# Joint key and query projections, a value bias added in a copy, weight scaling on GpSimd and a new step order in a fused transformer block

## The diff under test

1. The four KQ steps become one. It has two banks, one for each group of heads, and its matmuls span all 256 columns of x. ScalarE empties one bank and VectorE the other. The key bias comes in through a second row of `slopes` and not in the copy. The weights come in two transfers, one for each group.
2. The value bias of stages A and B is added to the transposed attention output in step W's copy. Step BO is gone, with its buffers.
3. The scaled weights of stage C and the key mask are made on GpSimd, in a step LW at the head of the list, and not on VectorE.
4. Four idle matmuls are ahead of the first transposes, not nine.
5. The list of steps has another order and other banks in all stages.

```diff
-XTA1@0+9 kQA1.1@1+1 xTA0@0+1 CN KQA1.0@2+1 KQA0.1@1 KQA0.0@0 xA1.1@23 cTB@4 XA0.1@10 XA0.0@23 vA@4 KB@0 MA0@3
-XA1.0@24 SA0.1@01 SA0.0@56 MA1@4 PA0.2@0 PA0.3 RA0.1 PA0.0@5 PA0.1 rA0.0 SA1.1@01 DA0.0@5 DA0.1@4 SA1.0@23 BO@5
-WA0@4+1 PA1.2@0 PA1.0@5 OA0@4 PA1.3 NA0 PA1.1 RA1.0 rA1.1 CTC@2 DA1.0@4 XTB0@5 DA1.1@0+1 QB0@5+2 WA1@0 OA1@4+1
...
+LW XTA0@0+4 XTA1@1+1 KQA@01 vA@2 CN CTB@0 XA0.0@31 XA0.1@20 KB@4 XA1.1@31 MA0@0 xA1.0@45 SA0.1@12 SA0.0@67 MA1@1
+PA0.2@2 PA0.3 rA0.1 PA0.0@6 PA0.1 SA1.0@12 rA0.0 DA0.0@6 DA0.1@7 SA1.1@45 wA0@7 OA0@1+1 NA0 PA1.0@4 PA1.1 RA1.0
+PA1.2@5 PA1.3 RA1.1 DA1.0@1 DA1.1@5 XTB0@4 cTC@7 QB0@4 WA1@5 OA1@1+1 NA1 QSB0@54 KC@7 xB0.2@56 xB0.0@12+3 xB0.1@34
...
-                elif name == "KQ":
-                    pe.wait_ge(slopes_loaded, 16)
-                    nc.tensor.matmul(dst[:, 0:P], slopes[:, n * P:(n + 1) * P], slopes[:, (2 + t) * P:(3 + t) * P],
-                                     start=True, stop=False)
-                    pe.wait_ge(early_loaded, 16)
-                    wait_emptied(pe, ("XT", "A", t, 0))
-                    mine = x_pad[:, PAD + t * P:PAD + (t + 1) * P]
-                    nc.tensor.matmul(dst[:, 0:P], w_own[:, n, :], mine, start=False, stop=True)
-                    mm = nc.tensor.matmul(dst[:, P:2 * P], w_own[:, 2 + n, :], mine, start=True, stop=True)
+            def own_projections(step):
+
+                both = [empty_banks(step.key + (n,)) for n in range(2)]
+                pe.wait_ge(slopes_loaded, 16)
+                for n in range(2):
+                    nc.tensor.matmul(both[n][:, 0:LQ], slopes[:, n * P:(n + 1) * P], slopes[:, 2 * P:], start=True,
+                                     stop=False)
...
+                wait_emptied(pe, *[("XT", "A", t, 0) for t in range(QT)])
+                for n in range(2):
+                    pe.wait_ge(early_loaded[n], 16)
+                    nc.tensor.matmul(both[n][:, 0:LQ], w_own[n][:, 0, :], x_pad[:, PAD:], start=False, stop=True)
+                    mm = nc.tensor.matmul(both[n][:, LQ:2 * LQ], w_own[n][:, 1, :], x_pad[:, PAD:], start=True,
+                                          stop=True)
+                    mm.then_inc(act_filled if by_act(step, step.key + (n,)) else dve_filled, 1)
...
-                if name == "BO":
-                    pe.wait_ge(cross_loaded, 16)
-                    pe.wait_ge(bias_cols, 2)
-                    for i in range(2):
-                        mm = nc.tensor.matmul(dst[:, i * D:(i + 1) * D], bvb[:, i, :], wo[:, i, :], start=True,
-                                              stop=True)
...
+                            if name == "W" and s != "C":
+                                dve.wait_ge(cols_loaded, 16)
+                                ins = nc.vector.tensor_scalar(dst, block_of, bv_cols[:, STAGE[s]:STAGE[s] + 1], None,
+                                                              ALU.add)
+                            else:
+                                ins = nc.vector.tensor_copy(dst, block_of)
...
+            def last_weights():
+                pool.wait_ge(cols_loaded, 16)
+                pool.wait_ge(cross_loaded, 16)
+                for i, gain in enumerate((gq_col, gc_col, gc_col)):
+                    nc.gpsimd.tensor_scalar(w_last[:, i, :], w_cross[:, 3 + i, :], gain, None, ALU.mult
+                                            ).then_inc(w_last_made, 1)
...
-                elif name == "BO":
-                    pool.wait_ge(dve_emptied, DVE_AT[step.key] + 1)
+                elif name == "V" and s == "A":
+                    pool.wait_ge(rows_loaded, 16)
                     for tile in range(QT):
                         pool.wait_ge(x_loaded[tile], 16)
-                        residual(tile, "A", x[0], bo2[:, 0, :])
+                        residual(tile, "A", x[0], bob[:, 0, :])
```

More of the change, by code:

```diff
@@ new lines @@
+PA0.2@2 PA0.3 rA0.1 PA0.0@6 PA0.1 SA1.0@12 rA0.0 DA0.0@6 DA0.1@7 SA1.1@45 wA0@7 OA0@1+1 NA0 PA1.0@4 PA1.1 RA1.0
+PA1.2@5 PA1.3 RA1.1 DA1.0@1 DA1.1@5 XTB0@4 cTC@7 QB0@4 WA1@5 OA1@1+1 NA1 QSB0@54 KC@7 xB0.2@56 xB0.0@12+3 xB0.1@34
+XTB1@0 QB1@0+3 xB0.3@12 VB@5 QSB1@30+2 xB0.4@45 xB0.6@67+1 mB0.0@1+1 xB0.5@23 mB0.1@0+1 SB0.1@45+1 xB0.7@01
+SB0.3@67 SB0.0@45 xB1.1@23 SB0.2@67 MB0.2@0 xB1.4@45+1 mB0.3@1 xB1.0@23 SB0.5@67 PB0.0@0 SB0.6@45 xB1.5@67 PB0.1
+RB0.0 xB1.2@23 SB0.4@45 MB1.0@0 XB1.3@67 SB0.7@23 SB1.0@01 XB1.7@45 PB0.2@6 SB1.1@23 XB1.6@74 mB1.1@0 DB0.0@5
@@ new lines @@
+PB0.3 RB0.1 MB1.2@4 SB1.2@23 DB0.1@6 SB1.3@01 SB1.5@45 MB1.3@7 wB0@6 OB0@2 SB1.4@01 NB0 SB1.6@67 PB1.0@3 tB0@0
+PB1.1 rB1.0 UB0.0@0 UB0.1@3 FB0@6 SB1.7@23 DB1.0@0 PB1.2@7 PB1.3 GB0 RB1.1 XTC0@0 DB1.1@7 YB0@0 QC0@2 WB1@7 OB1@0
+NB1 QSC0@27 XC0.0@02 TB1@3+1 xC0.1@67 xC0.7@45+1 UB1.1@3+1 UB1.0@2+1 xC0.3@67 xC0.5@01+3 mC0.0@4 FB1@5 SC0.0@67
+GB1 SC0.1@34+1 xC0.2@01 xC0.4@67+1 XTC1@5+1 VC@2 YB1@5 QC1@0 xC0.6@34+2 PC0.0@5 mC0.1@0+1 qSC1@67 MC0.2@2 SC0.3@01
+xC1.0@34+1 SC0.2@67 mC0.3@2+1 xC1.1@01 SC0.5@34 xC1.4@67 PC0.1 RC0.0 SC0.4@01 XC1.3@34 mC1.0@5+2 SC0.7@67 XC1.2@23
@@ L80 @@
+SC0.6@01+1 XC1.5@45 PC0.2@2 SC1.0@67 XC1.7@34 SC1.1@01 MC1.1@5 PC0.3 RC0.1 xC1.6@34 SC1.2@56 SC1.3@12 MC1.2@0
+PC1.0@7 SC1.4@56 SC1.5@34 MC1.3@1 PC1.1 rC1.0 SC1.6@56 DC0.0@1 SC1.7@34+1 DC0.1@7 DC1.0@2 PC1.2@1 PC1.3 RC1.1
+WC0@2+2 DC1.1@1 OC0@2 WC1@1 OC1@1 NC0 NC1
 """
@@ L94, in __init__ @@
         head = head.rstrip("01")
-        self.name, self.stage = (head, None) if head in ("BO", "CN") else (head[:-1], head[-1])
+        self.name, self.stage = (head, None) if head in ("LW", "CN") else (head[:-1], head[-1])
         self.key = (self.name, self.stage, self.tile, self.index)
@@ L101 @@
 BY_ACT = ("S", "U")
-BY_DVE = ("D", "O", "F", "BO")
+BY_DVE = ("D", "O", "F")
 def splits(step):
@@ L113, in parts_of @@
         return [(step.key + (g,), step.banks[g:g + 1]) for g in range(2)]
-    if step.name == "QS":
+    if step.name in ("QS", "KQ"):
         return [(step.key + (half,), step.banks[half:half + 1]) for half in range(2)]
@@ L128, in by_act @@
     if step.name == "KQ":
-        return (step.index == 0) != step.other
+        return key[-1] == 0
     return splits(step) or step.name == "K"
@@ L223, in one_batch @@
         minushalf, spare = sb("minushalf", [P, 8]), sb("spare", [P, 8])
-        ident, early, marks = sb("ident", [P, P]), sb("early", [P, 4 * P + 8]), sb("marks", [P, 4 * P], BF16)
+        ident, early, marks = sb("ident", [P, P]), sb("early", [P, 4 * P + 6]), sb("marks", [P, 4 * P], BF16)
         early_v, cols = sb("early_v", [P, P]), sb("cols", [P, 11])
-        slopes = sb("slopes", [1, 2 * P + LQ])
+        slopes = sb("slopes", [2, 2 * P + LQ])
         cross, feed = sb("cross", [P, 9 * P]), sb("feed", [P, 2 * FF])
-        w_own = early[:, 0:4 * P].rearrange("p (i n) -> p i n", n=P)
-        q_mask, q_own_col, k_own_col = early[:, 4 * P:4 * P + 2], early[:, 4 * P + 2:4 * P + 6], \
-            early[:, 4 * P + 6:4 * P + 8]
+        early_parts = early[:, 0:2 * P + 6], early[:, 2 * P + 6:]
+        w_own = [part[:, 0:2 * P].rearrange("p (i n) -> p i n", n=P) for part in early_parts]
+        q_mask, q_own_col = early[:, 2 * P:2 * P + 2], early[:, 2 * P + 2:2 * P + 6]
         identb, twice, band, first_band = (marks[:, i * P:(i + 1) * P] for i in range(4))
@@ L256, in one_batch @@
         x_loaded, ident_loaded = sems("x_loaded", QT), sem("ident_loaded")
-        early_loaded, early_v_loaded, cols_loaded = sem("early_loaded"), sem("early_v_loaded"), sem("cols_loaded")
+        early_loaded, early_v_loaded, cols_loaded = sems("early_loaded", 2), sem("early_v_loaded"), sem("cols_loaded")
         cross_b_loaded = sem("cross_b_loaded")
@@ L266, in one_batch @@
         mask_stacked = sem("mask_stacked")
-        half_set, zero_set, pad_set, mparts_set = sem("half_set"), sem("zero_set"), sem("pad_set"), sem("mparts_set")
+        half_set, pad_set, mparts_set = sem("half_set"), sem("pad_set"), sem("mparts_set")
         k_pad_set, idle_set = sem("k_pad_set"), sem("idle_set")
         values_zeroed, values_set = sem("values_zeroed"), sem("values_set")
-        mask_made, bias_cols, bias_made = sem("mask_made"), sem("bias_cols"), sem("bias_made")
+        mask_made = sem("mask_made")
         context_steps, context_power, context_normed = (sem("context_steps"), sem("context_power"),
@@ L323, in copied_blocks, with own_queries @@
                 yield rsb[:, t, :], src[:, 0:P]
+        def own_queries(n, i):
+            return q_own[:, n, :, :, :, :].rearrange("p t h i q -> p (t h) i q")[:, :, i, :]
         def windows(src):
-            return src[:, P:2 * P].rearrange("p (h q) -> p h q", q=BLK)
+            return src[:, LQ:2 * LQ].rearrange("p (w q) -> p w q", q=BLK)
         def group_rows(g, n):
@@ L350, in _ @@
                              ).then_inc(x_loaded[t], 16)
-            sp.dma_start(early[:, :], a["early"]).then_inc(early_loaded, 16)
+            for n in range(2):
+                sp.dma_start(early_parts[n], a[f"early{n}"]).then_inc(early_loaded[n], 16)
```

(97 more changed lines are left out.)

4 lines of the change are left out of this document (removed).

## The computation

```python
# stage A: windowed self-attention (64 keys back, ALiBi slopes)
x = layernorm(x + mha(x, x, bias=slope * (j - i), mask=(j <= i) & (i - j < 64)))
# stage B: cross-attention over the context, then the feed-forward part
x = layernorm(x + mha(x, ctx))
x = layernorm(x + gelu(x @ w1 + b1) @ w2 + b2)
# stage C: a second cross-attention with RMS norms
q, c = rmsnorm(x) @ Wq, rmsnorm(ctx)
out = rmsnorm(x + attention(q, c @ Wk, c @ Wv, mask) @ Wo)
```

## The kernel as it stood

| | before |
|---|---|
| median of 3 runs | 125.27 us (124.9 to 126.59) |
| profiled execution | 124.62 us, span of the slowest core 122.8 us |
| spans of the 8 cores | 113.8 to 122.8 us |
| TensorE matmul busy | 109.1 us (89%) |
| VectorE busy | 76.8 us (63%) |
| ScalarE busy | 68.6 us (56%) |
| GpSimd busy | 39.9 us (32%) |

### One profiled run, no edit

One profiled execution on the slowest core, in us unless ns is written; L12 is line 12 of the kernel. 1 busy time (PEld: TensorE's weight loads), 2 busy tenths in 40 slices (PEclk: granted clock), 3 DMA queues, 4 the chain that ended last, 5 costly groups with the idle time before them and its releaser, 6 DMA issues.

```text
span 122.8 us, 3651 instructions; the slowest of 8 cores (113.8 to 122.8 us)
## 1 busy us (share of the span) xinstructions
PE 109.1 (89%) x1459; PEld 71.7 (58%) x1459; DVE 76.8 (63%) x185; ACT 68.6 (56%) x119; POOL 39.9 (32%) x118
## 2 busy tenths in 40 slices
PE   6979979999999799988999898997999869998950
PEld 2447667777777473533566587663675536765630
DVE  4005305465336767999999742577989878974362
ACT  3223120004644336379999999625796897899400
POOL 8994400004502315722342230303316314241011
PEclk9999999999999999999999999999999999999995
DMA  4799300002489902586000000000000000000001
GB/s 69 128 272 351 102 0 5 0 0 90 166 166 166 180 13 74 187 180 84 3 5 0 5 0 5 0 0 0 5 0 0 5 3 0 5 0 5 5 0 43
DMA packets 6066, 7.14 MB, mean 58 GB/s; under 512 B 721, under 2 KB 5345, under 8 KB 5986
## 3 DMA queue, kind: packets, MB, share of 16 engines
q1 hardware_dynamic: 5728, 6.84, 23.9%
q10 hardware_dynamic: 290, 0.07, 0.3%
q0 software_dynamic: 32, 0.00, 0.0%
HBM read 5.19 MB, written 1.70 MB: 56 GB/s over the span
## 4 chain that ended last, share of the span: by engine, by line
PE 56%; issue 16%; DVE 8%; ACT 7%; POOL 5%; DMA 4%; SPq 1%; POOLq 1%; DVEq 0%
PE ps L515 9%; PE ps L424 7%; PE ps L466 7%; DVE negmax L809 5%; PE ps L453 5%; PE ps L489 5%; DMA early<-in_early_dram 4%; PE ps L583 3%; PE ps L559 2%; PE ps L577 2%; PE ps L644 2%; PE ps L554 2%; PE ps L560 1%; PE ps L596 1%; PE ps L432 1%
## 5 line engine op out<-in xcount | busy, mean ns | idle before, releaser
L809 DVE TENSOR_REDUCE negmax<-ps 128x2 f32<-128x1024 f32 (+1 forms) x40 | 38.1, 1004 | 2.9 <-PE ps L466 2.6
L715 ACT ACTIVATE probs<-ps 128x1024 f32<-128x1024 f32 x36 | 35.2, 1023 | 6.1 <-PE ps L483 4.9
L424 PE MATMUL ps<-idle 128*128 128x512 bf16 x53 | 19.8, 439 | 1.5 <-DVE idle L756 1.0
L515 PE MATMUL ps<-probs,vp 128*32 128x128 f32 (+1 forms) x640 | 19.8, 265 | 0.3 <-ACT probs L715 0.3
L515 PEld LDWEIGHTS ps<-probs,vp 128*32 128x32 f32 x640 | 15.1, 109 | 2.9 <-issue 0.7
L1024 POOL TENSOR_TENSOR rs<-ms,minushalf 128x1 f32<-128x1 f32 x8 | 4.5, 559 | 26.4 <-DVE ms L885 18.1
L809 DVE TENSOR_REDUCE m_own<-ps 128x4 f32<-128x512 f32 (+1 forms) x7 | 5.1, 764 | 8.0 <-PE ps L453 8.0
L424 PEld LDWEIGHTS ps<-idle 128*128 128x128 bf16 x53 | 5.0, 108 | 8.2 <-issue 3.0
L721 ACT CAST qst<-ps 3x256 bf16<-3x256 f32 x22 | 7.9, 360 | 2.2 <-PE ps L596 1.9
L466 PE MATMUL ps<-kstC,qst 64*128 64x512 bf16 x32 | 6.1, 383 | 2.2 <-DVE negmax L809 0.9
L453 PE MATMUL ps<-k_own,q_own 32*128 32x128 f32 x64 | 7.4, 397 | 0.7 <-issue 0.7
(11 more groups left out here) (146 smaller groups left out, 185.3 us busy)
## 6 DMA issues: line engine op xcount, KB each, us to landing
rows<-in_vectors_dram SPq DMA_DIRECT2D x1, 640.0 KB, 9.7
feed<-in_feed_dram SPq DMA_DIRECT2D x1, 512.0 KB, 8.7
sel<-in_c_sel_dram SPq DMA_DIRECT2D x1, 384.0 KB, 7.5
cross<-in_cross_dram SPq DMA_DIRECT2D x1, 384.0 KB, 10.2
k_parts_B<-ks SPq DMA_DIRECT2D x1, 384.0 KB, 2.9
kstB<-k_parts_B SPq DMA_DIRECT2D x2, 192.0 KB
k_parts_C<-ks SPq DMA_DIRECT2D x1, 384.0 KB, 2.9
kstC<-k_parts_C SPq DMA_DIRECT2D x2, 192.0 KB
```

What stands on the lines that cost most here:

```text
L424: nc.tensor.matmul(dst.rearrange("p (a b) -> p a b", b=P), idle[:, :], idle[:, :].rearrange("p (o b) -> p o b", o=1).to_broadcast([P, 4, P ...
L515: mm = nc.tensor.matmul(dst[32 * j:32 * j + 32, at:at + n], vp[i][:, 2 * t + c if s == "A" else c, 4 * quad + j, :], probs[t][:, src:src + ...
L715: ins = nc.scalar.activation(probs[t][:, n * 1024:(n + 1) * 1024].rearrange("p (g n) -> p g n", g=2), src, ACT.Exp, scale=SCALE)
L809: return nc.vector.tensor_reduce(dst, src, AX.X, ALU.max, negate=True)
```

## Measured

The kernel now needs 8.8% less time.

The kernel after takes 114.62 us (median of 4 runs, 114.07 to 116.02) against 125.21 us (124.90 to 126.59). The ratio is 0.912, with a 95% interval of 0.9031 to 0.921. That is 10.6 us less.

A forecast was written before the change was run, and what follows sets the result against it. TensorE's own work was taken to set the early time on the slowest core. Gains of 5.5 to 6 us, less about 1 us given back in other waits, led to a forecast of 120.0 us, range 114.5 to 124.0 us.

The forecast's parts named there:

- the level at which the work was priced: Early work of the slowest core: its matmuls counted at the 1.2 GHz level, 0.43 us per idle matmul of 512 columns.
- a core that keeps the high level, near 113 us: Better case: a core staying at 2.4 GHz ends near 113 us; set aside because the slowest of eight sets the time.
- the joint step: Stage A keys and queries: four steps, 7.5 us, become four matmuls, 3.4 us, slope matmuls mostly in the wait; 3.7 us less.
- the bias product: Leaves TensorE, and the first residual no longer waits for its copy: 1 us estimated for both.
- The prediction's way to a slower kernel: Four idle matmuls keep the level low some 6 us longer, stages B and C lose 2 us: 125.5 us.
- the residual that waited for it: First residual, begun only at 38.78 us, no longer waits for the bias product's copy; within the same 1 us.
- The scaled weights on GpSimd: Weight scaling moved from VectorE to GpSimd: a gain of 0 to 0.5 us.
- Stages B and C: From about 45 us on the same work only reordered: counted as 0, with 3 us either way.
- its 3 us either way: Uncertainty given to the reordered work from about 45 us on, which was itself counted as 0.

## Review

### Why the prediction was right in direction and half of the size

**Main cause.** The kernel went from 125.2 to 114.6 us, and the larger part of that is TensorE's clock between 9 and 27 us, not removed work. Before, seven of eight cores ran most of that stretch at the 1.2 GHz level. Two fell to it behind a wait of 1.2 to 1.3 us for the first weights, four behind one of 0.9 to 1.7 us for the copies of the first keys and queries, and the slowest had not risen by then. After, the joint projections are one unbroken run of matmuls, the value projection and the context transposes stand where the second wait was, and all eight cores are at the 2.4 GHz level from 10 to 12.6 us on. With twelve idle matmuls in those two waits of the old kernel, and nothing removed, it took 117.0 us: 7.9 us of the 10.6. With only the first wait filled it took 122.1 us, as four cores still fell behind the second. With only the second filled it took 116.3 us in a traced execution, in which no core fell, and 121.0 to 121.2 us in three without a trace. With only the value projection and the transposes moved back behind the first maxima in the new kernel, it took 131.0 us. In its traced execution one core stayed at 1.2 GHz from 13 to 37 us and ended 11.8 us later, with 2.2 us of new waits.

The Trainium skill, "TensorE: Matmul & The Clock Gate", Part 1, says that the array runs at half rate by default and that sustained activity releases it. The start of the traces agrees: the first idle matmuls of 512 columns take 0.43 us each, later ones 0.22 us. The middle does not: a core of the old kernel had a granted clock of 0.50 from 16 to 24 us while the profile shows TensorE busy for 4.00 of every 4 us.

**Wrong: the level at which the work was priced.** The prediction read that the slowest core ran at 1.2 GHz, and that a core which did not ended 9 us earlier, and then said that "the early work of the slowest core is priced at the low level", before and after alike. It named "a core that keeps the high level, near 113 us" only as a better case, set aside because the slowest of eight counts. It did not ask what made seven cores run low and one not, nor whether the change took that away for all. This is the step that failed: a change of level was in the sum at nothing, and it is worth 7.9 us. With the level no longer lost, the whole change is worth some 2.4 us (117.0 against 114.6 us; 0.937 and 0.912 of the old kernel measured beside each), where the prediction had 5.2 us. The two kernels are not quite at the same level there: the old one with its waits filled is high by 7 us, the new one from 10 to 12.6 us on. The one core that was high all along says much the same, 113.8 us before and 111.2 us after. How the 2.4 us divide among the joint step, the bias product and the order was not tried.

**Right in size, in part by luck: the joint step.** The prediction took four projections of 1.87 us (7.5 us) down to four matmuls of 0.86 us (3.4 us), with the slope matmuls mostly in the wait for the weights, and so 3.7 us less. On the slowest core the first maxima came 3.9 us earlier (12.39 against 16.25 us), but by other terms. From the first use of the weights the old steps took 7.9 us, in which there were two idle matmuls and a transpose, while the first slope product already lay in the wait; the new ones took 3.3 us, the end of them at the high level. The value projection and the transposes, now ahead of the maxima, gave 0.6 us of that back. On core 3 the maxima came 1.25 us later: its old steps had run at the high level, and its new slope matmuls, 2.0 us at the low one, held the first weight matmul until 7.49 us, where it had begun at 6.11 us.

**Harmless: four idle matmuls.** The prediction's way to a slower kernel was that four idle matmuls instead of nine ahead of the first transposes leave the level low for longer. With nine in the new kernel the time was 114.3 us, no difference that can be told. Seven cores rose by about 6 us, and most of them gained 1 to 2 us; one did not rise there and ended last.

**Small terms.** The bias product and the residual that waited for it were estimated at 1 us. On the slowest core the product had held TensorE for 0.55 us and TensorE had waited 0.18 us for the residual, some 0.7 us together; the residual now starts at 20.37 and not at 38.78 us. The scaled weights on GpSimd were counted as a gain of 0 to 0.5 us. In the trace they are a loss on the slowest core: the split of the stage B keys stood behind a weight transfer until 23.3 us, TensorE waited 2.27 us for those keys, and the clock fell to 0.57 behind that wait as well. With that step put later the split began at 18.8 us, and the time was 113.8 us, the same ratio to the old kernel (0.9117 against 0.912). Stages B and C were counted as 0; the traces show 0.4 us less by the median of the cores and 0.9 us more on the slowest.

**The numbers.** Forecast were 120.0 us and a range of 114.5 to 124.0 us. The forecast lies 0.3 to 0.8 us below its own sum (125.3 less 5.5 to 6, plus 1). The measured 114.62 us is at the very edge of the range, and the saving of 10.6 us is twice the 5.2 us forecast. That the range reached so far is luck: its 3 us either way were meant for the reordered later stages, which moved by less than 1 us, and not for the clock.

### What to carry to other kernels

Where single cores differ by several microseconds in the same stage, find what the early core did differently, and ask whether the change makes all cores do that; here that was worth 7.9 us, and all the rest of the change some 2.4 us. A short wait of TensorE in the first stretch of a kernel can cost far more than its length, so try useful matmuls in it, or idle ones: twelve idle matmuls alone brought 7.9 us here. With eight cores the slowest counts, so a gain that one core misses hardly shows in the time.

### What the runs showed of the hardware

- Once lost, the 2.4 GHz level stayed away for 10 to 17 us in the old kernel, although TensorE was busy nearly without a hole: on core 3 the clock was 0.50 from 16 to 24 us at 4.00 of every 4 us busy. With the wait put back into the new kernel, core 5 stayed low from 13 to about 37 us, and core 1 for some 4 us only.
- The length of a wait alone does not decide. In the old kernel core 6 waited 1.19 us for the weights and 0.88 us for the copies and kept the level; core 1 waited 0.37 us and 0.88 us and lost it behind the second. With the first wait filled, seven cores waited 0.88 us for the copies in one execution, and four of them kept the level. What else decides is open.
- The record reads 1.00 from the start, also while the matmuls still run at the low level. On core 3 after it is 1.00 from 9 to 12 us, and the weight matmuls there take 1.06 us, where with nine idle matmuls they took 0.59 us at the high level.
- It can also stay wrong later. For core 2 before it reads 1.00 throughout the low stretch:

```profile
16.00:20.00 4.00, 3.75 (x26) 2.82 (x26) 1.53 (x2) 0.15 (x1) 0.00 (x0) 1.00 0.00 0
```

but the maxima in it take as long as on the cores at 0.50. The Trainium skill, "TensorE: Matmul & The Clock Gate", Part 1, warns that the clock events in a trace have been seen to be unreliable; this trace agrees. The row of the chain that shows it (16 matmuls in 2.08 us, where 1.16 us is the time at 2.4 GHz):

```profile
16.25 2.08 PE ps L453 x16
```
